# A quantised gated block and a mixture of experts: the gate and up weights scaled and turned by one product with a diagonal, the second quantising in halves, and new orders on four engines

### What does this kernel compute?

```python
def _smooth_quant_linear(x, w):
    amax_x = jnp.max(jnp.abs(x), axis=0)
    amax_w = jnp.max(jnp.abs(w), axis=0)
    s = jnp.sqrt(jnp.maximum(amax_x, EPS) / jnp.maximum(amax_w, EPS))
    s = jnp.maximum(s, EPS)
    xs = x / s
    ws = w * s
    x_scale = jnp.maximum(jnp.max(jnp.abs(xs), axis=-1, keepdims=True), EPS) / QMAX
    w_scale = jnp.maximum(jnp.max(jnp.abs(ws), axis=-1, keepdims=True), EPS) / QMAX
    x_q = jnp.clip(jnp.round(xs / x_scale), -QMAX, QMAX)
    w_q = jnp.clip(jnp.round(ws / w_scale), -QMAX, QMAX)
    return x_q @ w_q.T * x_scale * w_scale.T
...
    h = _smooth_quant_linear(xe, guw)
    gate, up = jnp.split(h, 2, axis=-1)
    a = jax.nn.silu(gate) * up
    return _smooth_quant_linear(a, dw)
...
# the experts: each token goes to its best expert while there is a place (128 each)
dispatched = jnp.einsum('sec,sm->ecm', dispatch_mask, x)
h = jax.nn.gelu(jnp.einsum('ecd,edf->ecf', dispatched, w1))
expert_out = jnp.einsum('ecf,efd->ecd', h, w2)
combined = jnp.einsum('sec,ecm->sm', combine_weights, expert_out)
...
x = x + tanh(g_xattn) * gated_block(layernorm(x), gate_up_weight, down_weight)
x = x + tanh(g_ffn) * experts(layernorm(x), w_gate, w1, w2)
```

### Which lines change?

The weights' scaling no longer runs over the 128x256 weights. ScalarE scales the identity (128x128) to a diagonal, and TensorE multiplies the weights with it, which scales and transposes them at once. The second quantising is one step for the weights and one for the activations, and so are its turns and its moves. The orders of GpSimd, ScalarE, VectorE and TensorE are changed; the numbers of unused products (`fill`) go from 29 to 32 in all.

```diff
+        diag1 = wide_a[:, :, K * T:K * T + K * P].rearrange("p b (k i) -> p b k i", k=K)
...
-                    last = nc.scalar.activation(xs1[:, b, c], (bk[b][:, 0, k * T:(k + 1) * T], cw[:, b, k])[a],
-                                                ACT.Identity, scale=sc1[:, b, c:c + 1])
+                    if a == 0:
+                        last = nc.scalar.activation(xs1[:, b, c], bk[b][:, 0, k * T:(k + 1) * T],
+                                                    ACT.Identity, scale=sc1[:, b, c:c + 1])
+                    else:
+                        last = nc.scalar.activation(diag1[:, b, k], ident[:], ACT.Identity, scale=sc1[:, b, c:c + 1])
...
-                        ins = nc.tensor.transpose(bk[b][:, a, j * D + k * P:j * D + (k + 1) * P],
-                                                  xs1[:, b, a * K + k, j * P:(j + 1) * P], ident[:])
+                        dst = bk[b][:, a, j * D + k * P:j * D + (k + 1) * P]
+                        if a == 0:
+                            ins = nc.tensor.transpose(dst, xs1[:, b, k, j * P:(j + 1) * P], ident[:])
+                        else:
+                            ins = nc.tensor.matmul(dst, cw[:, b, k, j * P:(j + 1) * P], diag1[:, b, k], start=True,
+                                                   stop=True)
...
# SyncE: the load of w2(3) into cw
-            sp.wait_ge(scaled1[1], B)
+            sp.wait_ge(t2_ready[1], B)
...
# ScalarE: the second quantising and its moves
-            def quantise2(b):
+            def quantise2(b, a):
                 act.wait_ge(recip2_ready, b + 1)
-                for c in range(2 * J):
+                for c in range(a * J, (a + 1) * J):
...
-                last.then_inc(quant2, 1)
+                last.then_inc(quant2[a], 1)
-            def move2(b):
+            def move2_a(b):
+                act.wait_ge(t5_ready[0], b + 1)
+                nc.scalar.activation(aT2[:, b], bk[b][:, 0, 0:T], ACT.Identity, bias=-ROUND).then_inc(moved2[0], 1)
+            def move2_w(b):
+                act.wait_ge(t5_ready[1], b + 1)
+                nc.scalar.activation(wT2[:, b], bk[b][:, 1, 0:D + L], ACT.Copy).then_inc(moved2[1], 1)
...
# GpSimd: the rounding waits for the weights' half alone; the rest of the constants comes first
             def round2(b):
-                pool.wait_ge(quant2, b + 1)
+                pool.wait_ge(quant2[1], b + 1)
...
             pool.wait_ge(dve_consts, 1)
+            more_consts()
             rstd1(0)
...
-            more_consts()
...
# ScalarE's order behind the second quantising
-            gelu_table()
-            first_turned()
-            split_high(0, 1)
+            split_high(0, 1)
+            first_turned()
+            gelu_table()
             gelu(0, 0)
...
# VectorE's order: the four mean_eps steps (and others) move
-            mean_eps(2)
...
+            mean_eps(1)
...
-            mean_eps(0)
...
+            mean_eps(2)
...
+            mean_eps(0)
+            mean_eps(3)
...
# TensorE's order in the expert part
             expert_out(0, 0)
+            slots_turn(1)
             expert_out(0, 1, 0, 1)
             expert_out(0, 1, 1, 1)
-            slots_turn(1)
-            expert_out(0, 1, 2, 1)
-            expert_out(0, 1, 3, 1)
             hidden(1, 0)
             slots_turn(2)
             hidden(1, 1)
+            slots_turn(3)
             slot_gates()
             hidden(2, 0)
             hidden(2, 1)
-            slots_turn(3)
+            hidden(3, 0)
+            expert_out(0, 1, 2, 1)
+            expert_out(0, 1, 3, 1)
             expert_out(1, 0)
             expert_out(1, 1)
-            hidden(3, 0)
...
+            last_out_high()
             last_out_low()
-            last_out_high()
```

More of the change, by code:

```diff
@@ L212, in gated_smoothquant_moe_kernel @@
         scales_out_ready = sem("scales_out_ready")
-        quant2, rounded2, t5_ready, moved2 = sem("quant2"), sem("rounded2"), sem("t5_ready"), sem("moved2")
+        quant2, rounded2 = [sem("quant2a"), sem("quant2w")], sem("rounded2")
+        t5_ready, moved2 = [sem("t5a_ready"), sem("t5w_ready")], [sem("moved2a"), sem("moved2w")]
         o_ready, x1_ready, row_x_ready = sem("o_ready"), sem("x1_ready"), sem("row_x_ready")
@@ L440, in _ @@
             round1(0, 1)
-            gate_w(1)
             round1(0, 0)
             root1(3)
+            gate_w(1)
+            gate_w(2)
+            gate_w(3)
+            round1(1, 1)
             round1(1, 0)
-            more_consts()
-            gate_w(2)
-            round1(1, 1)
             round1(2, 1)
@@ L450, in _ @@
             act_product(0)
-            gate_w(3)
             round1(3, 1)
@@ L457, in _ @@
             root2(1)
-            root2(2)
             row_part(0)
             row_part(1)
+            root2(2)
             act_product(3)
@@ L464, in _ @@
             round2(1)
+            row_part(2)
+            row_part(3)
             scales_out(0)
             scales_out(1)
-            row_part(2)
-            row_part(3)
             scales_out(2)
             round2(2)
-            scales_out(3)
             round2(3)
@@ L474, in _ @@
             norm2(0, 0)
+            scales_out(3)
             norm2(0, 1)
@@ L479, in _ @@
             rstd2(2)
+            rstd2(3)
             norm2(2, 0)
-            rstd2(3)
             norm2(3, 0)
@@ L506, in _ @@
             act.wait_ge(dve_consts, 1)
+            act.wait_ge(consts, 3)
             nc.scalar.activation(unused[:], mhalf[:, 0:1], ACT.Silu)
@@ L560, in scale2 @@
                                      scale=sc3[:, b, 1:2]).then_inc(scaled2, 1)
-            def quantise2(b):
+            def quantise2(b, a):
                 act.wait_ge(recip2_ready, b + 1)
-                for c in range(2 * J):
+                for c in range(a * J, (a + 1) * J):
                     last = nc.scalar.activation(qf2[:, b, c], bk[b][:, 0, c * I:(c + 1) * I], ACT.Identity,
                                                 scale=q2r[:, b, c:c + 1], bias=ROUND)
-                last.then_inc(quant2, 1)
-            def move2(b):
-                act.wait_ge(t5_ready, b + 1)
-                nc.scalar.activation(aT2[:, b], bk[b][:, 0, 0:T], ACT.Identity, bias=-ROUND)
-                nc.scalar.activation(wT2[:, b], bk[b][:, 1, 0:D + L], ACT.Copy).then_inc(moved2, 1)
+                last.then_inc(quant2[a], 1)
[5 more added lines that the diff above has]
+                nc.scalar.activation(wT2[:, b], bk[b][:, 1, 0:D + L], ACT.Copy).then_inc(moved2[1], 1)
             def square2(b):
@@ L629, in _ @@
             norm1(2)
+            scale1(0, 0)
             scale1(0, 1)
-            scale1(0, 0)
             scale1(1, 0)
@@ L634, in _ @@
             scale1(2, 1)
+            scale1(2, 0)
             quantise1(0, 1)
-            scale1(2, 0)
             quantise1(0, 0)
+            tanh_gates()
+            quantise1(1, 1)
             quantise1(1, 0)
-            quantise1(1, 1)
             move_row1(0)
@@ L645, in _ @@
             quantise1(2, 0)
+            silu(0)
+            move1(1)
+            quantise1(3, 1)
+            move1(2)
             move_row1(1)
[L647 to L650, removed]
             quantise1(3, 0)
@@ L659, in _ @@
             silu(3)
-            quantise2(0)
+            quantise2(0, 1)
+            quantise2(0, 0)
             scale2(2)
-            tanh_gates()
-            quantise2(1)
+            quantise2(1, 1)
+            quantise2(1, 0)
             scale2(3)
[L665 to L668, removed]
+            move2_w(0)
+            move2_a(0)
+            move2_a(1)
+            quantise2(2, 0)
+            move2_w(1)
+            quantise2(2, 1)
+            quantise2(3, 1)
+            quantise2(3, 0)
             square2(0)
-            move2(2)
+            move2_a(2)
+            move2_w(2)
+            move2_w(3)
+            move2_a(3)
             square2(1)
-            move2(3)
-            split_high(0, 0)
             square2(2)
             square2(3)
+            split_high(0, 0)
+            split_high(0, 1)
+            first_turned()
             gelu_table()
-            first_turned()
-            split_high(0, 1)
             gelu(0, 0)
@@ L684, in _ @@
             half_logits()
+            gelu(1, 0)
+            turned(2)
+            gelu(1, 1)
             split_high(1, 0)
-            turned(2)
-            split_high(1, 1)
-            gelu(1, 0)
             hidden_high(1, 0)
-            gelu(1, 1)
             hidden_high(1, 1)
             turned(3)
+            split_high(1, 1)
             for e in range(2, E):
@@ L1071, in _ @@
             bn(1)
+            norm1(0)
             aggr(1)
+            amax_w(0)
             var(1)
-            norm1(0)
-            amax_w(0)
             bn(2)
@@ L1081, in _ @@
             var(2)
+            amax_w(1)
             floor_w(0)
             product_w(0)
-            amax_w(1)
+            guard_w(1)
             ratio1(0)
-            guard_w(1)
```

(135 more changed lines are left out.)

### What did one profiled run look like?

How to read it: one execution, slowest core, us unless ns; L and a number is a source line. 1 busy time by engine, 2 the same in 40 slices (tenths; PEclk the granted TensorE clock), 3 DMA queues, 4 the chain that set the end, 5 groups by cost and what they waited for, 6 DMA issues and landing times.

```text
span 106.4 us, 2184 instructions
## 1 busy us (share of the span) xinstructions
PE 94.4 (89%) x729; PEld 80.2 (75%) x729; DVE 83.6 (79%) x244; ACT 71.7 (67%) x158; POOL 58.5 (55%) x102
## 2 busy tenths in 40 slices
PE   0996879998787999999999999999999999999940
PEld 0334457977645977889879998999989999899930
DVE  1499999999894799999668499999959659397510
ACT  5003999999899899935635919997839658395000
POOL 6063679898988589968777401461705206051141
PEclk9999999999999999999999999999999999999998
DMA  1889498969991683410387899999999801001011
GB/s 8 282 261 368 149 366 302 338 202 399 324 331 38 184 306 108 165 35 6 99 292 293 252 346 389 366 361 332 329 421 356 294 7 42 8 0 55 0 49 49
DMA packets 14602, 22.66 MB, mean 213 GB/s; under 512 B 1287, under 2 KB 13063, under 8 KB 13568
## 3 DMA queue, kind: packets, MB, share of 16 engines
q1 hardware_dynamic: 13824, 20.46, 56.1%
q0 software_dynamic: 768, 2.07, 5.4%
HBM read 20.46 MB, written 2.10 MB: 212 GB/s over the span
## 4 chain that ended last, share of the span: by engine, by line
PE 52%; DVE 31%; issue 4%; POOL 4%; DMA 3%; POOLq 1%; ACT 1%; DVEq 0%
PE bk L1430 27%; PE bk L1441 13%; PE bk L1443 6%; DVE am L806 4%; DMA x<-in_x 3%; DVE x L887 3%; DVE st L730 3%; DVE am L753 2%; DVE am L759 2%; PE bk L1377 2%; POOL sc L382 2%; PE bk L1414 2%; DVE am L866 1%; POOLq L39 1%; DVE prio L902 1%
## 5 line engine op out<-in xcount | busy, mean ns | idle before, releaser
L499 POOL DMA_INDIRECT out<-xrow,sidx x8 | 13.4, 1676 | 30.7 <-DVE xrow L1053 23.0
L1430 PE MATMUL bk<-rows_w,w_sb 128*128 128x128 f32 x192 | 23.1, 276 | 0.1
L1430 PEld LDWEIGHTS bk<-rows_w,w_sb 128*128 128x128 f32 x192 | 22.2, 192 | 0.4 <-DVE rows_w L993 0.2
L1441 PE MATMUL bk<-w2p,hh 128*128 128x512 f32 x56 | 20.8, 410 | 0.3
L1443 PE MATMUL bk<-w2p,hl 128*128 128x256 f32 x56 | 15.7, 281 | 0.0
L591 ACT ACTIVATE w2p<-w_sb 128x1024 fp32r<-128x1024 f32 x12 | 12.3, 1053 | 5.0 <-PE bk L1443 5.0
L1041 DVE TENSOR_TENSOR hl<-bk,hh 128x512 fp32r<-128x512 f32 x16 | 10.8, 687 | 5.4 <-ACT hh L612 5.4
L1032 DVE TENSOR_TENSOR w2p<-w_sb,w2p 128x1024 fp32r<-128x1024 f32 (+1 forms) x13 | 14.4, 1136 | 0.3
L1441 PEld LDWEIGHTS bk<-w2p,hh 128*128 128x128 f32 x56 | 10.6, 188 | 2.8 <-issue 0.6
L605 ACT ACTIVATE bk<-bk 128x512 f32<-128x512 f32 x16 | 9.4, 586 | 3.6 <-PE bk L1430 3.6
L1248 PE MATMUL bk<-identb,upper 128*128 128x512 bf16 x29 | 9.1, 456 | 2.7 <-POOL upper L312 2.7
(11 more groups left out here) (177 smaller groups left out, 225.3 us busy)
## 6 DMA issues: line engine op xcount, KB each, us to landing
w_sb<-in_w SPq DMA_DIRECT2D x12, 1024.0 KB, 6.8
x<-in_x SPq DMA_DIRECT2D x4, 256.0 KB, 4.1
cw<-in_ctx_gu SPq DMA_DIRECT2D x4, 256.0 KB, 4.9
cw<-in_w SPq DMA_DIRECT2D x1, 1024.0 KB, 5.5
out<-x SPq DMA_DIRECT2D x4, 256.0 KB, 2.5
x<-in_w SPq DMA_DIRECT2D x1, 1024.0 KB, 5.6
wide_a<-in_w SPq DMA_DIRECT2D x1, 1024.0 KB, 5.2
wide_b<-in_w SPq DMA_DIRECT2D x1, 1024.0 KB, 8.3
```

The source lines that it names most:

```text
L499: nc.gpsimd.indirect_dma_start(out_rows, bass.IndirectOffsetOnAxis(ap=sidx[:, e:e + 1], axis=0), yo[:, e % 2, :], None, bounds_check=last_ ...
L1430: ins = nc.tensor.matmul(HB[e % 2][:, m, n * C:(n + 1) * C], wv[:, k, f:f + P], xgT[:, e % B, k], start=(k == 0), stop=(k == K - 1))
L1441: nc.tensor.matmul(YB[e % 2], hh[:, e % 2, n], w2p[:, e % 2, n].rearrange("p a d -> p (a d)"), start=(n == 0), stop=False)
```

### How fast was the old version?

| | before |
|---|---|
| median of 3 runs | 108.38 us (108.36 to 108.96) |
| profiled execution, its own time | 108.19 us |
| its span | 106.4 us |
| PE busy | 94.4 us (89%) |
| DVE busy | 83.6 us (79%) |
| ACT busy | 71.7 us (67%) |
| POOL busy | 58.5 us (55%) |
| chain that ended last | PE 52%, DVE 31%, POOL 4%, issue 4%, DMA 3%, ACT 1% |

### What happened to the run time?

Slower: a run takes 1.0% more time than it did.

The changed kernel takes 109.59 us (median of 4 runs, 109.04 to 109.96) against 108.38 us before: a ratio of 1.0102, with a 95% interval of 1.0052 to 1.0152. It is slower by about 1.1 us where 1.1 us less had been forecast. The profiled execution took 109.54 us, with a span of 107.7 us (before 106.4 us).

A forecast was written before the change was run, and what follows sets the result against it. Small steps passed between four engines bound it to about 48 us, with ScalarE full early, then TensorE from 60 to 100 us; 108.4 - 1.0 - 0.6 + 0.5 gave 107.3 us, range 105.6 to 109.0.

The forecast's parts named there:

- the 1.6 us: The forecast's two gains together: 1.0 us from shorter weight scalings on ScalarE and 0.6 us from quantising in halves.
- the expert stretch: From 60 to 100 us, TensorE always busy: the new order can only keep its length or lose; put at nothing.
- a slower kernel, at 109.9 us: Early gain disappears and splitting for the third expert is held up, starving TensorE by 1 us; slower by over 1%: 0.18.
- the early gain: Before the first expert's hidden product: 1.0 us from shorter scalings and 0.6 us from halves; lost if VectorE sets the pace.
- The shorter scaling on ScalarE: Early stretch, ScalarE full: each weight scaling shrinks from 502 ns to 377 ns; 8 of them save about 1.0 us.
- Quantising in halves: GpSimd's rounding of the weights starts after two of four activations; 0.6 us of its 1.2 us wait counted as gain.
- the last two additions: At the end, high products before low: both additions (0.48 us each) follow one another after TensorE finishes; plus 0.5 us.
- The products that replace the transposes: On TensorE: plain products are as many as the transposes they replace, and TensorE has room there; no time added.

### Why was the prediction wrong?

The main cause of the measured outcome: the new order of VectorE puts the preparation of the gathered rows of expert 3 (counted from 0) ahead of the softmax. VectorE waited 2.75 us for the gather there, the softmax came late, and TensorE stood for 1.18 us before the product of the gates. With the softmax ahead again, the kernel took 108.32 us against 108.44 us of the kernel before in the same series (ratio 0.9999, where the change as it was had 1.0102).

Between the forecast and the measured time lie about 2.2 us. This wait accounts for 1.1 us (by these ratios) to 1.4 us (by the traces); most of the rest, 0.9 us, is gains that did not come (with both orders put back 0.7 us of the 1.6 us were there). Without the wait the kernel was level with the kernel before, and not faster.

- The step that failed, and that made the kernel slower: the expert stretch, in which TensorE has no idle time, can only keep its length or lose by the new order, and was put at nothing. The stretch from the first hidden product to the addition that waits for TensorE's last product grew by 1.13 us (54.39 to 55.52 us). The premise was nearly right: before, TensorE was busy 11.73 of 12 us from 48 to 60 us and all the time from 60 to 100 us, so what it waits for moves the end. But nothing was weighed of what VectorE's order makes it wait for. The two lines that swapped places, `expert_in(3)` (the rows of expert 3) and `softmax`, are in the change, though the part of the diff shown above leaves them out. VectorE did its instructions in the order in which they are written: from 54.2 us the softmax's input was there, and VectorE went on waiting for rows to 56.5 us. The Trainium skill says the same (PSUM — Partial Sum Buffer, Engine vs sequencer instructions: the queues of ScalarE, VectorE and GpSimd are "strict FIFO"), and the trace agrees with its 2.75 us.
- The prediction did name a slower kernel, at 109.9 us, by two things together: the early gain disappears because VectorE sets the pace, and a later end of the first expert's output product delays the splitting of the third expert's factors, which starves TensorE by 1 us. The first is in keeping with the runs (next point). The second did not happen: with the softmax put back and TensorE's new order kept, the stretch took 54.10 us, 0.29 us less than before, and its trace shows no wait of TensorE there. TensorE did lose about 1 us, but to another cause, so that this number comes close to the measured 109.59 us is in part luck.
- The shorter scaling on ScalarE was to save 1.0 us, because ScalarE was full. This step failed too. A scaling became 400 ns long, not the 377 ns it was priced at, so eight of them save 0.8 us; and none of it reached the end. The kernel before with the diagonal and nothing else took 108.38 us, a ratio of 1.0008 (0.9983 to 1.0033), and the second quantising (`amax3`) began 20.74 us after VectorE's first step in both. ScalarE was busy 10.99 of 11 us from 14 to 25 us, but VectorE was nearly as full with 10.79. In that run ScalarE's busy time fell by 0.6 us, which came back as 0.6 us of new waits, for GpSimd's scales and VectorE's reciprocals. That VectorE is the engine that sets the pace there is what the profile before says, whose chain of work that ended last runs through VectorE's steps from 4 to 25 us; the run shows only that ScalarE alone does not. No run took work from VectorE.
- Quantising in halves was to gain 0.6 us. It was mis-sized: in the changed kernel and in its variants with one or both orders put back, the stretch from the start of the second quantising to the first step behind it (`add_x`) takes 0.26 us less (11.74 instead of 12.00 us). These kernels have the other new orders of that stretch as well, so the 0.26 us are not the halves' alone. Nor do they reach the experts: counted from VectorE's first step, the first hidden product came after 43.73 us before and after 43.53 to 44.05 us in these four.
- At the end the last two additions were to follow one another, for 0.5 us more. This was right in mechanism and size: they start 0.52 us apart behind TensorE's last product, because VectorE still adds the low product first and that one now ends last. Putting the low products ahead again took the ratio from 1.0102 to 1.0061 alone, and from 0.9999 to 0.9934 beside the softmax (0.4 and 0.7 us).
- The products that replace the transposes were counted as equally many. So they are in the program, 16 and 16, but the trace has two instructions for each of these products and one for each transpose, and the kernel before with the diagonal alone has 745 TensorE instructions instead of 729. It had no price in time that the runs show (ratio 1.0008, 0.9983 to 1.0033).

With both orders put back the rest of the change is faster than the kernel before: 107.71 us, ratio 0.9934 (0.9906 to 0.9961), 0.7 us. Of these the traces place 0.2 to 0.3 us in the expert stretch (54.10 and 54.18 us with the softmax ahead, 54.39 us before). Where the rest comes from stays open.

### What carries over to other kernels?

When orders are laid anew, read on every engine, off the critical path too, what each step that moved ahead waits for: a wait for a transfer that is put ahead of a step whose input is ready delays all that stands behind it on that engine, here 2.75 us, of which 1.1 to 1.4 us reached the end. A stage in which one engine is busy all the time is not for that reason set by it: where a second is nearly as full, time that the first saves can turn into its waiting (here 0.6 us saved, 0.6 us waited, the time unchanged). Where the last step takes two partial results in a fixed order, issue the one first that it takes first, so that this use runs under the other: 0.5 us here.

### What was not expected of the hardware?

The gathers of one expert's rows took very different times to land, though each asks for 128 rows. The first, issued at 48.02 us, let the weight load that waits for it start at 51.14 us, after 3.1 us. The one for expert 3, issued at 51.37 us, 0.23 us behind a 1 MB load of weights, landed at 56.50 us, after 5.1 us. The Trainium skill (DMA: Bandwidth & Descriptors, Queues, rings and completion order) has each DMA engine take turns between its queues packet by packet; the times agree with a gather that shares the engines with the load, but no run took away the load, or the earlier gathers that the one for expert 3 was issued behind.

A diagonal that replaces a transpose is not free on TensorE. For tiles of the same size and 16 of each in the program, the products leave 32 weight loads of 191 ns and the transposes 16 of 141 ns, and TensorE is busy 4.4 us with the products and 2.5 us with the transposes. In the kernel's time the runs show no price for it (1.0008 with the diagonal alone). In the changed kernel, 0 to 52 us:

```profile
L1291 PE MATMUL bk<-wide_a,cw 128*128 128x128 f32 x32 | 4.4, 285 | 0.2 <-ACT wide_a L534 0.2
...
L1291 PEld LDWEIGHTS bk<-wide_a,cw 128*128 128x128 f32 x32 | 3.8, 191 | 1.1 <-ACT wide_a L534 1.1
...
L1289 PE MATMUL bk<-ident,wide_a 128*128 128x128 f32 x16 | 2.5, 276 | 0.0
...
L1289 PEld LDWEIGHTS bk<-ident,wide_a 128*128 128x128 f32 x16 | 1.8, 141 | 0.2 <-ACT wide_a L531 0.2
```
